# Criss-cross attention: the residual x added by accumulating DRAM-to-DRAM DMAs instead of on GpSimd

### What does this kernel compute?

```python
x = x + criss_cross(group_norm(x))          # x: (4, 512, 128, 128) float32

q, k, v = proj(Wq, bq), proj(Wk, bk), proj(Wv, bv)      # 64, 64 and 512 channels
e_row = einsum('bchw,bchi->bihw', q, k)
e_col = einsum('bchw,bcjw->bjhw', q, k);  e_col[diagonal] = -inf
attn = softmax(concatenate([e_row, e_col], axis=1), axis=1)
out = einsum('bihw,bchi->bchw', a_row, v) + einsum('bjhw,bcjw->bchw', a_col, v)
```

### What was edited?

In images 0 to 2 attention no longer loads x or adds it on GpSimd: DVE adds the rows to `acc`, which holds the columns and the bias alone, and ACT stores that. During the scores of the next image GpSimd issues 64 DMAs of 512 KB that read x from DRAM and add it to the stored output in DRAM (`accum_op=ALU.add`); the first 16 stand between its copies of k_low, the other 48 behind them. The last image keeps x in its chunks. The feed ring then holds v alone in images 0 to 2, and the last chunk of each of them also loads the head of the next image's x and prepares its first parts on DVE; the weights and the next x tile are loaded at that chunk's end. The loop over images is unrolled in the program.

```diff
--- before.py
+++ after.py
@@ -234,6 +234,7 @@
         att_done = [sem(f"att_done{s}") for s in range(S)]
         bias_set = sem("bias_set")
         x_added = sem("x_added")
+        residual_in = [sem(f"residual_in{k}") for k in range(KC)]
         pace = {e: sem(f"pace_{e}") for e in ("sp", "pool", "dve", "pe")}
 
         CONSTS = 9 * 16
@@ -251,15 +252,27 @@
         NF = NG // PER
         STORED = 16 * NF // S
 
-        FEEDS = [("v", 1, u) for u in range(NF)]
+        V_FEEDS = [("v", d, u) for d in (1, 0) for u in range(NF)]
+        X_FEEDS = [("v", 1, u) for u in range(NF)]
         for u in range(NF):
-            FEEDS += [("x", 0, u), ("v", 0, u)]
-        FEED_USES = [len(range(t, len(FEEDS), FEED)) for t in range(FEED)]
+            X_FEEDS += [("x", 0, u), ("v", 0, u)]
+        ROWS_BEGUN = V_FEEDS.index(("v", 0, 0)) + FEED + 1
+
+        def feeds(b):
+
+            return V_FEEDS if b < NB - 1 else X_FEEDS
+
+        def feed_uses(b, t):
+
+            return len(range(t, len(feeds(b)), FEED))
+
         BANK_ALL = BANK_PROJ + BANK_SCORE + BANK_ATT
 
         x_pix = x.rearrange("b (k p) h w -> b p k (h w)", p=P)
         x_chunk = x.rearrange("b (k p) h w -> b k p h w", p=P)
         out_chunk = out.rearrange("b (k p) h w -> b k p h w", p=P)
+        x_rows, out_rows = (a.rearrange("b (k p) h w -> b k p (h w)", p=P) for a in (x, out))
+        PIECE = H * W // UNITS
 
         by_row = (q_pair, k_high, k_low)
 
@@ -285,20 +298,18 @@
 
         def per_image(eng, body):
 
-            if NB > 1:
-                with eng.Fori(0, NB - 1) as b:
-                    body(b, True)
-            body(NB - 1, False)
+            for b in range(NB):
+                body(b, b < NB - 1)
 
         def stand(eng, name):
 
             eng.sem_inc(pace[name], 1)
 
-        def wait_feed(eng, m, kind, d, u):
-
-            at = FEEDS.index((kind, d, u))
+        def wait_feed(eng, b, c, kind, d, u):
+
+            at = feeds(b).index((kind, d, u))
             t = at % FEED
-            eng.wait_ge(feed_in[t], 16 * (m * FEED_USES[t] + at // FEED + 1))
+            eng.wait_ge(feed_in[t], 16 * (b * KC * feed_uses(0, t) + c * feed_uses(b, t) + at // FEED + 1))
             return t
 
         def unit_pair(d, u):
@@ -342,33 +353,34 @@
             sp.dma_start(w_dram, region_w[:]).then_inc(w_stored, 16)
             sp.wait_ge(w_stored, 16)
 
+            def x_load(b, i, q):
+                if not isinstance(i, int):
+                    for s in range(NS):
+                        sp.wait_ge(parts_ready[s], b * NI + i)
+                for half in range(2):
+                    ks = slice(half * KC // 2, (half + 1) * KC // 2)
+                    at = PIX if isinstance(i, int) and i == 0 else 0
+                    sp.dma_start(x_pair[q][:, ks, at:NS * PIX],
+                                 x_pix[b][:, ks, lanes_at(i * NS * PIX + at, NS * PIX - at)]).then_inc(x_in[q], 16)
+
+            def x_heads(b):
+                sp.dma_start(x_pair[0][:, :, 0:PIX], x_pix[b][:, :, 0:PIX]).then_inc(x_head, 16)
+                x_load(b, 0, 0)
+
+            def weights():
+                sp.dma_start(region_w[:], w_dram).then_inc(w_in, 16)
+
             def image(b, more):
-                def x_load(i, q):
-                    if not isinstance(i, int):
-                        for s in range(NS):
-                            sp.wait_ge(parts_ready[s], b * NI + i)
-                    for half in range(2):
-                        ks = slice(half * KC // 2, (half + 1) * KC // 2)
-                        at = 0 if isinstance(i, int) and i > 0 or not isinstance(i, int) else PIX
-                        sp.dma_start(x_pair[q][:, ks, at:NS * PIX],
-                                     x_pix[b][:, ks, lanes_at(i * NS * PIX + at, NS * PIX - at)]).then_inc(x_in[q], 16)
-
-                for s in range(NS):
-                    sp.wait_ge(parts_ready[s], b * NI + 1)
-                stand(sp, "sp")
-                sp.dma_start(x_pair[0][:, :, 0:PIX], x_pix[b][:, :, 0:PIX]).then_inc(x_head, 16)
-                for s in range(S):
-                    sp.wait_ge(att_done[s], b * KC * 2 * NT + 1)
-                sp.wait_ge(x_added, (b * KC + 1) * NG)
-                sp.dma_start(region_w[:], w_dram).then_inc(w_in, 16)
-                x_load(0, 0)
-                x_load(1, 1)
+                if b == 0:
+                    x_heads(0)
+                    weights()
+                    x_load(0, 1, 1)
                 if more:
                     for s in range(NS):
                         stat_load(b, 0, s)
                 with sp.Fori(1, NI // 2) as j:
                     for q in range(2):
-                        x_load(j * 2 + q, q)
+                        x_load(b, j * 2 + q, q)
                         if more:
                             for s in range(NS):
                                 stat_load(b, j * 2 + q - 1, s)
@@ -388,29 +400,50 @@
                     sp.wait_ge(v_stored[s], 32 * NI * (b + 1) + 32)
                 sp.wait_ge(logit_done, (b * 2 + 1) * UNITS)
                 stand(sp, "sp")
-                with sp.Fori(0, KC) as c:
+                def fill(c, turn):
                     m = b * KC + c
 
-                    for at, (kind, d, u) in enumerate(FEEDS):
-
+                    order = feeds(b)
+                    for at, (kind, d, u) in enumerate(order):
+
+                        if turn and at == ROWS_BEGUN:
+                            x_heads(b + 1)
                         t = at % FEED
                         ago = 0 if at >= FEED else 1
-                        kind0, d0, u0 = FEEDS[at - FEED] if not ago else FEEDS[t + (FEED_USES[t] - 1) * FEED]
+                        kind0, d0, u0 = order[at - FEED] if not ago else order[t + (feed_uses(b, t) - 1) * FEED]
                         last0 = u0 * PER + PER - 1
-                        if kind0 == "v":
+                        if ago and isinstance(c, int) and c == 0:
+                            pass
+                        elif kind0 == "v":
                             sp.wait_ge(att_done[last0 % S], step_done(m - ago, d0, last0))
                         else:
-                            sp.wait_ge(x_added, (m - ago + 1) * NG + last0 + 1)
+                            sp.wait_ge(x_added, (c - ago) * NG + last0 + 1)
                         rows = slice(u * FR, (u + 1) * FR)
                         if kind == "v":
                             if d == 0:
-                                src = v_rows_dram[bass.ds(c, 1), :, rows].rearrange("a w r n -> (a w) r n")
+                                src = v_rows_dram[lanes_at(c, 1), :, rows].rearrange("a w r n -> (a w) r n")
                             else:
-                                src = v_dram[:, bass.ds(c, 1), :, rows].rearrange("g a r w n -> g (a r) (w n)")
+                                src = v_dram[:, lanes_at(c, 1), :, rows].rearrange("g a r w n -> g (a r) (w n)")
                             sp.dma_start(v_feed[t].rearrange("p r t c -> p (r t c)"), src).then_inc(feed_in[t], 16)
                         else:
                             sp.dma_start(x_feed[t].rearrange("p (r w) -> p r w", r=FR),
                                          x_chunk[b][c][:, rows, :]).then_inc(feed_in[t], 16)
+
+                    if turn:
+                        for t in range(IN_W):
+                            kind, d, u = order[t + (feed_uses(b, t) - 1) * FEED]
+                            last = u * PER + PER - 1
+                            sp.wait_ge(att_done[last % S], step_done(m, d, last))
+                        weights()
+                        for s in range(S):
+                            sp.wait_ge(att_done[s], step_done(m, 0, NG - S + s))
+                        x_load(b + 1, 1, 1)
+
+                fill(0, False)
+                with sp.Fori(1, KC - 1 if more else KC) as c:
+                    fill(c, False)
+                if more:
+                    fill(KC - 1, True)
 
             per_image(sp, image)
 
@@ -442,15 +475,26 @@
                         last = nc.gpsimd.tensor_tensor(x_low[s][:, k], wide[:, k], x_high[s][:, k], ALU.subtract)
                     last.then_inc(parts_ready[s], 1)
 
-                for q, s in ((0, 1), (1, 0), (1, 1)):
-                    group(0, q, s)
+                def residual(k, f):
+                    cut = lanes_at(f * PIECE, PIECE)
+                    pool.dma_start(out_rows[b - 1][k][:, cut], x_rows[b - 1][k][:, cut],
+                                   accum_op=ALU.add).then_inc(residual_in[k], 16)
+
+                def pair(j, q):
+                    for s in range(NS):
+                        group(j, q, s)
+
+                group(0, 0, 1)
+                pair(0, 1)
                 with pool.Fori(1, NI // 2) as j:
                     for q in range(2):
-                        for s in range(NS):
-                            group(j, q, s)
+                        pair(j, q)
 
 
```

(47 more changed lines are left out.)

### What does the profiler show before the change?

How to read it: one execution, slowest core, us unless ns; L and a number is a source line. 1 busy time by engine, 2 the same in 40 slices (tenths; PEclk the granted TensorE clock), 3 DMA queues, 4 the chain that set the end, 5 groups by cost and what they waited for, 6 DMA issues and landing times.

```text
span 3808.7 us, 75767 instructions
## 1 busy us (share of the span) xinstructions
PE 2998.4 (79%) x25884; PEld 1982.8 (52%) x25884; DVE 2048.2 (54%) x3144; ACT 1279.9 (34%) x3168; POOL 2213.2 (58%) x2068
## 2 busy tenths in 40 slices
PE   0799987666599997866669999685667999977666
PEld 0344446655544444766544444475664444466565
DVE  8666678322266668722246666862224555584222
ACT  0233337322233334732203333562221333364222
POOL 0699970444489995044459999214447999803444
PEclk9999998887799999888879999898788999988877
DMA  9798961899989893199998988149997777507999
GB/s 382 269 321 306 322 207 39 310 376 385 371 284 321 307 321 129 57 377 377 384 359 301 322 307 301 61 155 379 369 390 290 237 235 237 193 9 284 379 385 363
DMA packets 560309, 1085.57 MB, mean 285 GB/s; under 512 B 31648, under 2 KB 294816, under 8 KB 559520
## 3 DMA queue, kind: packets, MB, share of 16 engines
q1 hardware_dynamic: 190512, 680.59, 48.3%
q10 hardware_dynamic: 369648, 402.97, 29.8%
HBM read 678.71 MB, written 404.75 MB: 284 GB/s over the span
## 4 chain that ended last, share of the span: by engine, by line
PE 61%; DMA 21%; DVE 7%; POOL 4%; issue 3%; ACT 3%; SPq 0%; DVEq 0%; ACTq 0%; POOLq 0%
PE banks L493 55%; DMA feed_tiles<-v_rows_scratch 13%; POOL region_c L471 4%; DMA feed_tiles<-x_dram 3%; DVE region_b L962 3%; DMA out_dram<-region_c 2%; DMA region_a<-x_dram 2%; DVE region_c L980 2%; PE banks L518 2%; ACT region_c L783 1%; PE banks L580 1%; PE banks L581 1%; PE banks L612 1%; PE banks L578 1%; ACT region_c L769 1%
## 5 line engine op out<-in xcount | busy, mean ns | idle before, releaser
L493 PE MATMUL banks<-region_w,region_b 128*128 128x512 f16 x6144 | 1404.9, 379 | 4.7 <-issue 4.7
L471 POOL TENSOR_TENSOR region_c<-region_c,feed_tiles 128x512 f32<-128x512 f32 x352 | 437.4, 1266 | 1119.7 <-ACT region_c L783 941.7
L493 PEld LDWEIGHTS banks<-region_w,region_b 128*128 128x128 f16 x6144 | 595.5, 98 | 715.7 <-issue 35.7
L1056 DVE SCALAR_TENSOR_TENSOR region_c<-banks,region_c 128x512 f32<-128x512 f32 x512 | 353.1, 692 | 969.7 <-PE banks L493 572.5
L717 ACT ACTIVATE region_b<-banks 128x512 f16<-128x512 f32 x512 | 306.9, 599 | 816.2 <-PE banks L493 816.2
L932 DVE SCALAR_TENSOR_TENSOR region_b<-banks,region_b 128x512 f16<-128x512 f32 x512 | 352.6, 689 | 406.1 <-ACT region_b L717 402.0
L493 PE MATMUL banks<-region_b,region_w 128*128 128x128 f16 (+1 forms) x3840 | 510.6, 291 | 74.6 <-DVE region_b L897 43.9
L493 PE MATMUL banks<-region_a,feed_tiles 128*128 128x128 f16 x4224 | 352.2, 257 | 274.9 <-DMA feed_tiles<-v_rows_scratch 274.6
L493 PEld LDWEIGHTS banks<-region_a,feed_tiles 128*128 128x128 f16 x4224 | 317.4, 118 | 307.6 <-DMA feed_tiles<-v_rows_scratch 169.1
L493 PEld LDWEIGHTS banks<-region_b,region_w 128*128 128x128 f16 x3840 | 293.9, 101 | 264.8 <-issue 82.9
L783 ACT ACTIVATE region_c<-banks,vectors 128x512 f32<-128x512 f32 x512 | 339.9, 688 | 106.0 <-DMA out_dram<-region_c 73.8
(11 more groups left out here) (122 smaller groups left out, 4041.4 us busy)
## 6 DMA issues: line engine op xcount, KB each, us to landing
region_b<-x_dram SPq DMA_DIRECT2D x156, 1024.0 KB, 6.7
v_rows_scratch<-region_b ACTq DMA_DIRECT2D x128, 1024.0 KB, 5.6
v_scratch<-region_b ACTq DMA_DIRECT2D x128, 1024.0 KB, 8.0
out_dram<-region_c ACTq DMA_DIRECT2D x256, 512.0 KB, 6.7
feed_tiles<-x_dram SPq DMA_DIRECT2D x176, 512.0 KB, 8.4
feed_tiles<-v_rows_scratch SPq DMA_DIRECT2D x176, 512.0 KB, 8.7
feed_tiles<-v_scratch SPq DMA_DIRECT2D x160, 512.0 KB, 6.2
feed_tiles<-x_dram SPq DMA_DIRECT2D x64, 1024.0 KB, 7.3
```

The costliest lines, as they stand in the source:

```text
L471: nc.gpsimd.tensor_tensor(part, part, x_feed[t][:, u % PER * PIX:(u % PER + 1) * PIX], ALU.add).then_inc(x_added, 1)
L493: last = pe.matmul(dst, left[a](k), right[c](k), start=(at == 0), stop=(at == len(passes) - 1))
L1056: nc.vector.scalar_tensor_tensor(out=part, in0=bank4[:, s].rearrange("p (r n) -> p r n", r=R), scalar=ATT_DOWN, in1=part, op0=ALU.mult, op ...
```

### What were the times without the change?

| what | value |
|---|---|
| time, median of 3 runs | 3806.92 us (3804.54 to 3809.37) |
| the profiled execution | 3810.45 us, span 3808.7 us |
| busy in the span | PE 2998.4 us (79%), POOL 2213.2 (58%), DVE 2048.2 (54%), ACT 1279.9 (34%) |
| chain that ended last | PE 61%, DMA 21%, DVE 7%, POOL 4% |
| HBM | read 678.71 MB, written 404.75 MB, 284 GB/s over the span |

### What happened to the run time?

Change in run time: +0.44%.

| | median | runs |
|---|---|---|
| before | 3806.2 us | 3799.64 to 3809.37 |
| after | 3822.42 us | 3821.32 to 3823.74 |

The kernel became slower by 0.44%: ratio 1.0044, 95% interval 1.0033 to 1.0055. The profiled execution took 3821.71 us, its span is 3819.9 us.

A forecast was written before the change was run, and what follows sets the result against it. The prediction took attention to be bound by the DMA engines: -240 us for chunks, -30 us for turns and +126 us for spilled accumulations gave -144 us, 3663 us, range 3570 to 3870 us.

The forecast's parts named there:

- What the shorter chunks save: Attention of images 0 to 2: without x each of 12 chunks gets 20 us shorter, 240 us in all.
- three turns to the next image: End of attention: preparing the next image's head during the last chunk saves 10 us of each 28 us turn, 30 us.
- an accumulation costs two streams: Accumulating DMAs: engines also read the stored result, so 33.5 MB per image take up to 168 us; taken were 155 to 168.
- What spills into attention: Next image's attention: 40 to 50 us of accumulation per image do not fit beside scores and logits and run there.
- free DMA time beside scores and logits: Scores and logits: 125 us at a DMA share of 0.15 offer about 115 us for accumulations.
- issuing costs little: Scores: GpSimd's k_low copies have slack against VectorE and TensorE, so issuing DMAs between them should cost little; no size given.
- GpSimd blocked on issuing: Milder rival: GpSimd blocks on issuing and holds the scores back, near 3850 us; no own chance, slower overall 0.32.
- The last image: Last image's attention: no term of its own, only one of the three spills counted at 42 us each.
- give-back of 126 us: Attention after images 0 to 2: accumulations spilling there cost 3 x 42 = 126 us of the saving.

### Why was the prediction wrong?

Forecast were 3663 us, 144 us less than before; measured were 3822.4 us, 16 us more. The main cause: adding x to the stored output by accumulating DMAs costs 288.7 us, more than the 273.6 us that taking x out of the attention chunks saves. With the accumulations left out the kernel took 3533.7 us, with them 3822.4 us, before the change 3807 us. An accumulation of 512 KB occupies the sixteen DMA engines for 2.87 us (2.83 and 2.99 us by the pages of two variants of the kernel), where the x load that it replaces occupied them for 1.36 us, and only 34 or 35 of an image's 64 were issued before the next attention, which these engines bound already.

- **What the shorter chunks save: right in sum, by luck.** Forecast were 20 us for each of 12 chunks without x and 10 us for each of three turns to the next image, whose head is prepared early, 270 us together; without the accumulations it was 273.6 us. But the first three chunks of an image saved 26 us each (234 us in nine, where the forecast had 180), and the last chunk with the turn and the projection behind it only 41 us in three images (forecast 90). The pause from the last row add to the next image's first v fell from 15 to 19 us to 14.6 us, about 3 us and not 10, and the last chunk, in which the next head is now loaded and prepared, still took 76 to 79 us, against 86 to 88 before. What in that chunk costs this time wasn't tested.
- **That an accumulation costs two streams: right in kind, somewhat short.** The forecast took 155 to 168 us for 64 accumulations; they need 64 x 2.87 = 184 us of the engines. With plain copies in their place the engines needed 1.54 us for 512 KB and the kernel 3570.0 us, so it is the accumulation that is dear, not the path from DRAM to DRAM. That the price is a second read is argued, not shown: no counter has it. The Trainium skill (Collectives: The Full Stack, "The bandwidth ceiling: the fold count and why AG ≠ RS ≠ AR") says that a reduction emits two source reads where a copy emits one, on the same ring, and so runs at about half the rate; the 1.86 times here is near that, for accumulations on one core.
- **What spills into attention: this step failed.** The forecast set a need of 155 to 168 us against 115 us of free DMA time beside scores and logits and got 40 to 50 us. The accumulations used 94.5 us of the engines there, at a DMA share of 0.77, and of the 184 us some 90 were left, twice as much. The spill is a small difference of two large terms: 16 to 29 us more need and 20 us less room doubled it. The room was too large already by the forecast's own row, since 125 us at a share of 0.15 leave 106 us. In images 1 and 2 the spill cost 69 and 71 us from attention on; why less than the 90 us of engine time stays open. With only 32 of 64 accumulations attention took within 3 us of what it took with none, and the kernel 3589.1 us.
- **That issuing costs little: wrong.** GpSimd's copies of k_low stand between the issues and were held back: 69.4 us for sixteen instead of 24 us, and the scores ended 9 us later per image. Scores and logits became 13 to 17 us longer per image, 44 us in three. The copies are not all of it: 14 of the 44 us are a longer way through DRAM for the rows that shift the logits, beside engines that are now busy. With plain copies in place of the accumulations the copies of k_low took 38.5 to 40.0 us, and scores and logits were as long. The forecast had named GpSimd blocked on issuing as a rival, at about 3850 us; it came in part, here and in the last image.
- **The last image: not seen.** The forecast gave it the same spill as the others and no more. But there x is still added by GpSimd, behind the issues in its queue, and the first x add began 129.6 us into the chunk. With VectorE adding x in that image the kernel took 3782.8 us, 39.6 us less; 65 us of the last image's 103 us remained, with the engines fully busy; with 32 or no accumulations per image they are gone.

The forecast give-back of 126 us was therefore 289 us. The stages show 287 of them: 44 us in scores and logits, 69 and 71 us for the spill in images 1 and 2, and 103 us in the last image, of which about 40 are the order of work on GpSimd. With it the forecast would have been -270 + 289 = +19 us; measured were +16.

Open stays why the engines stood at 0.77 to 0.81 and not at 1.0 beside scores and logits, with accumulations and with plain copies alike. GpSimd waited there between the issues; what for, the trace doesn't say, and no run tested it.

### What carries over to other kernels?

Moving a transfer out of a DMA-bound stage pays by the engine time that it takes away there, less that part of its new engine time that doesn't fit elsewhere; so the new form's price and the room must both be known to a few per cent before a spill is worked out as their difference. An accumulating DMA is to be priced by its own time, not by the bytes of its source: 2.87 us for 512 KB here, against 1.36 us for a load. A forecast whose sum comes out may still have its terms wrong; check each against its own stage. Work behind DMA issues on an engine that takes its queue in order, as GpSimd did here, waits when those issues wait, so a stage's own inputs shouldn't stand behind a long row of background transfers.

### What did the runs show of the hardware?

- An accumulating DRAM-to-DRAM DMA of 512 KB held the sixteen DMA engines for 2.87 us, a plain DRAM-to-DRAM copy of the same bytes for 1.54 us. Its issue on GpSimd took 1051 ns on average, that of the copy 582 ns.
- The page counts an accumulated byte once: 100.68 MB on GpSimd's queue in either case. GB/s therefore understate what the engines do, and the DMA share has to be read: 155 GB/s at a share of 0.77.
- GpSimd issued accumulations in bursts of at most three and then waited, up to 18.7 us beside attention; its compute instructions behind them started only after the last issue (0.5 us after it in the last image).
